# Third norm of three routed batches moved from VectorE to ScalarE, with the shift formed on GpSimd

## Chip, cores and metric

The kernel runs on one core of one Trainium2 chip. The metric is device time in microseconds of one execution: the median of the runs of a kernel. The profile shows one execution, taken by the hardware profiler.

## What is computed

A decoder layer on x, 4 batches of 512 positions by 128 channels: a mixer, cross attention with a ReLU feature map, and a mixture of 8 experts of which each position takes 2. Ahead of each part stands a layer norm without weights. The reference, cut to the parts around the change:

```python
def _layernorm(x, axis=-1, eps=1e-05):
    m = jnp.mean(x, axis=axis, keepdims=True)
    v = jnp.var(x, axis=axis, keepdims=True)
    return (x - m) / jnp.sqrt(v + eps)
...
x = x + _L0_attn_ref(_layernorm(x, axis=-1), ...)
x = x + _L0_xattn_ref(_layernorm(x, axis=-1), ctx_1024, ...)
x = x + _L0_ffn_ref(_layernorm(x, axis=-1), router_w, w_gate, w_up, w_down)
# in the last one: softmax of (normed x) @ router_w.T, top 2 of 8 experts,
# silu(gate) * up, down, and the sum of both experts by their shares
```

The third of these norms is the one that the change touches.

## The kernel before

A batch is four tiles of 128 positions by 128 channels (`TPB` = 4, `NB` = 4 batches). The state X stays in SBUF. Each engine has its own program in order, and the engines are tied by semaphores; the order is written out by hand.

The work goes through three phases: a first phase with the mixer and the keys of all batches, then four attention stages, one per batch, then the expert blocks. An attention stage has 16 heads (`H`). For each head PE makes the features (`features`, three matmuls of 512 columns, lines 246 to 248) into one of two banks; ACT applies relu to the bank (line 632) and a copy with a small bias that gives q (line 640 through the helper at line 548); PE makes the numerators from q (line 1156), three heads after the features (`LAG` = 3); DVE takes the reciprocal of the denominators (line 888) and adds the four weighted tiles to X (line 892, `weighted_sum`). The waits that tie a head: features of head h wait for relu of head h - 2, as there are two banks, and numerators for weighted sums two heads back, as the banks of num are used in turn.

While the stage of batch n runs, the batch before, m = n - 1, is normed and routed, so each engine's `attention(n, m)` has steps of the routing at fixed heads of its own program. Because of the lag, the last three heads of batch m are numerators at heads 0 to 2 of PE's stage n. DVE then makes the moments of batch m (`third_moments`, lines 895 to 901). GpSimd's `third_norm` (lines 486 to 496) adds the epsilon to the variance (line 489), waits until the scatters of the earlier batch have landed, forms rstd by a power (line 494), and copies the destinations into the rows (line 495). DVE's `third_norm` (lines 903 to 907) makes four tiles of normed rows, after its weighted sum of head 1 (`DVE_NORM` = 1). PE transposes the rows after its head 6 (`turn_rows`, line 1162), ACT copies the transposed tile out to y3T and makes the second copy of the rows after q of its head 6 (`turned_rows`, `second_rows`), and PE makes the router's logits after its head 7 (line 1168). DVE's softmax starts with the maximum of the logits (line 923), after its weighted sum of head 3; the rest of the routing follows at DVE's heads 4 to 7, and GpSimd's scatters at its heads 13 to 15. In the stage of batch 3 DVE also makes the table of the first 16 expert blocks.

The last batch has no attention stage beside it: its norm and routing stand among the first expert blocks, with the norm on DVE.

The semaphore `ln3_step` counts the steps of the third norm on GpSimd (two per batch), `y3_done` the normed tiles, `tb_full` the transposes.

Of the kernel before, what the change touches and what calls it, by code (L numbers as in the profile page):

```python
# [16 lines left out]
ALU = mybir.AluOpType  # L17
ACT = mybir.ActivationFunctionType
AX = mybir.AxisListType

P = 128
NB = 4
POS = 512
TPB = POS // P
# [32 lines left out]
def decoder_kernel(nc, x, ctxT, wuv, bu, bv, woaT, bo, coef, wk, wv, wq, wo, projT, router, wgu, wd,  # L57
                   out, xs, ys):
    with ExitStack() as ctx:
        def sb(name, shape, dt=F32, stack=ctx):  # L60
            return stack.enter_context(nc.sbuf_tensor(name, shape, dt))
# [5 lines left out]
        X = sb("X", [P, TILES, P])  # L67
# [12 lines left out]
        moments = sb("moments", [P, TILES, 2])  # L80
        moments_b = sb("moments_b", [P, TPB, 2])
        rstd = sb("rstd", [P, TPB])
        l_max = sb("l_max", [P, TPB])
        var_eps = sb("var_eps", [P, TPB])
        p_mhalf = sb("p_mhalf", [P, TILES])
# [48 lines left out]
        rows = sb("rows", [P, TOPK, TPB, ROW])  # L134
# [33 lines left out]
        with ExitStack() as second:  # L168
# [49 lines left out]
        ln3_stats, ln3_moments, ln3_step, y3_done, y3T_done, y3_twice = map(  # L218
            sem, ("ln3_stats", "ln3_moments", "ln3_step", "y3_done", "y3T_done", "y3_twice"))
# [16 lines left out]
        def t_job(kind, n):  # L236

            order = [("xn", 0)]
            for m in range(1, NB):
                order += [("xn", m), ("y2", m - 1)]  # L240
            order += [("y2", NB - 1)]
            return order.index((kind, n))
# [11 lines left out]
        def tile_of(n, t):  # L254

            return X[:, TPB * n + t, :] if isinstance(n, int) else \
                X[:, bass.ds(n * TPB + t, 1), :].rearrange("p a c -> p (a c)")
# [10 lines left out]
        PE_MIXER, PE_Y2, ACT_Y2, DVE_Y2, POOL_LN2 = 1, 6, 6, 3, 2  # L268
        POOL_NORM = 3
        SCATTER = (13, 13, 14, 15)  # L270
        DVE_NORM = 1
        DVE_ROUTE = (3, 4, 4, 4, 5, 5, 5, 6, 7, 7)
        ACT_Y3 = 6
        ACT_EXP = 8
# [8 lines left out]
        def wait_past(eng, semaphore, value):  # L283

            if not isinstance(value, int) or value > 0:
                eng.wait_ge(semaphore, value)
# [9 lines left out]
        def wait_alone(eng, semaphore, value):  # L296

            eng.wait_ge(semaphore, value)
            if not isinstance(value, int):
                eng.sem_inc(waits_passed, 1)  # L300
# [92 lines left out]
        def _(pool):  # L393
            g = nc.gpsimd
# [91 lines left out]
            def third_norm(m):  # L486

                wait_alone(pool, ln3_moments, m * TPB + TPB)
                g.tensor_scalar(var_eps[:, :], moments_b[:, :, 1], LN_EPS, None, ALU.add).then_inc(ln3_step, 1)

                if not isinstance(m, int) or m > 0:
                    wait_alone(pool, sent, m * 16 * TOPK * TPB)
                pool.wait_ge(ln3_step, m * 2 + 1)
                g.tensor_tensor(rstd[:, :], var_eps[:, :], p_mhalf[:, 0:TPB], ALU.pow).then_inc(ln3_step, 1)
                g.tensor_copy(rows[:, :, :, P].bitcast(I32),
                              batch4(dest, m).rearrange("p a k t -> p (a k) t")).then_inc(dest_done, 1)

            def batch4(t, m):
                return t[:, m:m + 1, :, :] if isinstance(m, int) else t[:, bass.ds(m, 1), :, :]
# [22 lines left out]
            def last_routing():  # L522
                third_norm(NB - 1)
# [13 lines left out]
        def _(act):  # L537
            a = nc.scalar
# [8 lines left out]
            def copy(dst, src, **kw):  # L547
                return a.activation(dst, src, ACT.Copy, **kw)  # L548
# [11 lines left out]
            def y2T_high(n):  # L560
                act.wait_ge(t_full, t_job("y2", n) + 1)
                copy(y2T_hi[:, n, :], t_bank).then_inc(y2T_hi_done, 1)
# [5 lines left out]
            for n in range(NB):  # L568
# [20 lines left out]
                for i in range(4):  # L589
# [3 lines left out]
                    dst, bias = (v_hist[:, n, i, :], bias_v) if i < 2 else (u_sb[:, i - 2, :], bias_u)  # L593
# [17 lines left out]
            act.wait_ge(ks_free, UNITS * NB)  # L611
            act.wait_ge(wq_lo_done, NG)

            def turned_rows(m):
                act.wait_ge(tb_full, m + 1)
                copy(y3T[:, :], t_bank).then_inc(y3T_done, 1)

            def second_rows(m):

                act.wait_ge(y3_done, m * TPB + TPB)  # L620
                copy(rows[:, 1, :, 0:P], rows[:, 0, :, 0:P]).then_inc(y3_twice, 1)

            def exponentials(m):
                act.wait_ge(route, m * ROUTE_STEPS + 3)
                a.activation(l_exp[:, :, :], l_sub[:, :, :], ACT.Exp).then_inc(exp_done, 1)

            def attention(n, m):
                for k in range(H):
                    f = n * H + k
                    act.wait_ge(z_full, f + 1)  # L630
                    wait_past(act, q_done, f - 1)
                    a.activation(relu_z[:, k % 2, :], z_bank[k % 2], ACT.Relu).then_inc(relu_done, 1)  # L632

                    wait_past(act, num_done, (f - 3) * TPB)
                    act.wait_ge(relu_done, f + 1)
                    if f == 0:
                        act.wait_ge(o_prod, NB)
                    copy(q[:, k % 4, :], relu_z[:, k % 2, :], bias=RELU_EPS).then_inc(q_done, 1)
                    if m is None and k == ACT_Y2:
                        y2T_high(NB - 1)  # L640
                    if m is not None and k == ACT_Y3:
                        turned_rows(m)
                        second_rows(m)
                    if m is not None and k == ACT_EXP:
                        exponentials(m)

            over_batches(act, attention, lambda: None)


# [22 lines left out]
        def _(dve):  # L672
# [52 lines left out]
            def residual(n):  # L725

                dve.wait_ge(o_full, n + 1)
                dve.wait_ge(biased, n + 1)
                part = X[:, TPB * n:TPB * (n + 1), :].rearrange("p t c -> p (t c)")
                v.tensor_tensor(part, part, o_bank, ALU.add).then_inc(o_free, 1)  # L730
                dve.wait_ge(o_free, n + 1)
                for t in range(TPB):
                    v.bn_stats(stats[:, t, :], X[:, TPB * n + t, :]).then_inc(ln2_stats, 1)
                dve.wait_ge(ln2_stats, TPB * (n + 1))
                for t in range(TPB):
                    v.bn_aggr(moments_b[:, t, :], stats[:, t, :]).then_inc(ln2_moments, 1)

            def second_norm(n):
                dve.wait_ge(ln2_step, 2 * (n + 1))
                for t in range(TPB):  # L740
                    v.tensor_scalar(y2[:, t, :], X[:, TPB * n + t, :], moments_b[:, t, 0:1], rstd[:, t:t + 1],
                                    ALU.subtract, ALU.mult).then_inc(y2_done, 1)

            def y2T_low(n):
                dve.wait_ge(y2T_hi_done, n + 1)
                lo(y2T_lo[:, n, :], t_bank, y2T_hi[:, n, :]).then_inc(t_free, 1)
# [148 lines left out]
            def third_moments(m):  # L895
                wait_alone(dve, att_done, m * H * TPB + H * TPB)
                for t in range(TPB):
                    v.bn_stats(stats[:, t, :], tile_of(m, t)).then_inc(ln3_stats, 1)
                wait_alone(dve, ln3_stats, m * TPB + TPB)
                for t in range(TPB):  # L900
                    v.bn_aggr(moments_b[:, t, :], stats[:, t, :]).then_inc(ln3_moments, 1)

            def third_norm(m):
                dve.wait_ge(ln3_step, m * 2 + 2)
                for t in range(TPB):
                    v.tensor_scalar(rows[:, 0, t, 0:P], tile_of(m, t), moments_b[:, t, 0:1], rstd[:, t:t + 1],
                                    ALU.subtract, ALU.mult).then_inc(y3_done, 1)
# [61 lines left out]
            def attention(n, m):  # L969
                if m is not None:  # L970
                    third_moments(m)
                    steps = list(zip(DVE_ROUTE, routing(m), strict=True))
                for k in range(H):
                    if m is None and k == 0:
                        residual(NB - 1)
                    weighted_sum(n, k)
                    if m is None and k == 0:
                        second_norm(NB - 1)
                    if m is None and k == DVE_Y2:
                        y2T_low(NB - 1)  # L980
                    if m is not None:
                        if k == DVE_NORM:
                            third_norm(m)
                        for at, step in steps:
                            if at == k:
                                step()
                        if n == NB - 1 and k >= H // 2:
                            i = 4 * (k - H // 2)
                            table_steps(0, EARLY, i, i + 4)
# [315 lines left out]
```

## Time and profile before

| | |
|---|---|
| median of 3 runs | 298.36 us (298.33 to 298.7) |
| the profiled execution, its own time | 296.72 us |
| its span, first to last instruction | 294.9 us |
| PE busy | 254.8 us, 86% of the span |
| DVE busy | 195.5 us, 66% |
| ACT busy | 169.3 us, 57% |
| POOL (GpSimd) busy | 124.4 us, 42% |
| mean granted TensorE clock | 0.966 of full speed |

Busy shares are means over phases with different limits, so a change in one stage is read in that stage. The time is the span and what lies around it. PE is TensorE's matmuls and PEld its weight loads, DVE is VectorE, ACT is ScalarE, POOL is GpSimd.

### The profile page before, as it was taken

The page shows a single profiled execution, that of the slowest core. Times are in us where ns is not written, and L with a number is a line of the kernel's source. Part 1 is how long each engine was busy: PE and PEld are TensorE (multiplying, and loading weights), DVE is VectorE, ACT ScalarE, POOL GpSimd, SP SyncE. Part 2 cuts the span into 40 slices and gives each one's busy share as a digit, 9 for nine tenths or more (in the row PEclk, how much of TensorE's full clock was granted, in tenths as well). Part 3 has the DMA queues.
Part 4 walks back from the last instruction along what each step waited for, and adds up shares of the span by engine and source line. Part 5 has one row for each costly group of instructions (what it writes and reads, how often), then busy time and mean ns, then how long its engine had stood idle before and what let it go on. Part 6 is the DMA issues. An engine that isn't in the chain of part 4 may idle for free.

```text
span 294.9 us, 5876 instructions
## 1 busy us (share of the span) xinstructions
PE 254.8 (86%) x1700; PEld 213.9 (73%) x1700; DVE 195.5 (66%) x743; ACT 169.3 (57%) x347; POOL 124.4 (42%) x181
## 2 busy tenths in 40 slices
PE   6999999989989999989998999863978999888700
PEld 2758676666879998879887988652978988888700
DVE  5768658486869889898889898898395222222206
ACT  1665564555687777757775777550565655555500
POOL 7459999451010001017301730171347777755610
PEclk9999999999999999999999999997799999999965
DMA  6999999920030000001000100013678778777348
GB/s 187 328 203 185 190 188 178 189 45 0 2 129 17 0 0 3 1 2 54 20 1 0 58 19 0 6 50 92 173 203 226 238 222 239 219 202 216 106 159 270
DMA packets 38448, 34.07 MB, mean 116 GB/s; under 512 B 3581, under 2 KB 31234, under 8 KB 38288
## 3 DMA queue, kind: packets, MB, share of 16 engines
q1 hardware_dynamic: 34384, 28.50, 42.9%
q0 software_dynamic: 2272, 4.24, 4.1%
q10 hardware_dynamic: 1760, 0.94, 1.2%
q8 instruction: 15, 0.25, 0.3%
q14 instruction: 17, 0.14, 0.2%
HBM read 19.80 MB, written 14.32 MB: 116 GB/s over the span
## 4 chain that ended last, share of the span: by engine, by line
PE 50%; DVE 23%; SPq 8%; issue 8%; DMA 7%; POOL 2%; ACT 1%; DVEq 0%; POOLq 0%
PE num L1156 13%; DVE X L892 8%; PE bank L1117 5%; PE num L1095 4%; PE bank L246 3%; PE bank L248 3%; PE bank L247 3%; PE bank L1020 3%; PE bank L1059 3%; SPq L372 2%; SPq L365 2%; PE num L246 2%; PE num L247 2%; PE num L248 2%; DMA xb<-dispatched 2%
## 5 line engine op out<-in xcount | busy, mean ns | idle before, releaser
L1156 PEld LDWEIGHTS num<-kvw_sb,q 128*128 128x128 f32 x512 | 65.6, 190 | 15.4 <-ACT q L548 6.5
L892 DVE SCALAR_TENSOR_TENSOR X<-num,rden,X 128x128 f32<-128x128 f32 x256 | 72.1, 344 | 7.0 <-DVE rden L888 0.5
L1156 PE MATMUL num<-kvw_sb,q 128*128 128x130 f32 x512 | 69.0, 278 | 5.7 <-DVE X L892 5.7
L509 POOL DMA_INDIRECT dispatched<-rows,slot_i x32 | 31.3, 979 | 56.7 <-DVE slot_i L965 48.2
L632 ACT ACTIVATE relu_z<-bank 128x512 f32<-128x512 f32 x64 | 38.1, 596 | 25.0 <-PE bank L248 24.6
L529 POOL DMA_INDIRECT expert_out<-yo,xb x39 | 38.0, 975 | 24.6 <-ACT yo L662 13.8
L999 DVE TENSOR_TENSOR hid<-bank,silu_g 128x256 f32<-128x256 f32 x39 | 16.5, 423 | 42.2 <-ACT silu_g L658 42.2
L1231 PE MATMUL bank<-xT,wgu_sb 128*128 128x128 f32 x312 | 42.6, 281 | 1.2 <-issue 1.2
L548 ACT ACTIVATE q<-relu_z 128x512 f32<-128x512 f32 x64 | 40.4, 632 | 5.6
L1231 PEld LDWEIGHTS bank<-xT,wgu_sb 128*128 128x128 f32 x312 | 39.0, 196 | 1.4 <-issue 1.4
L246 PE MATMUL bank<-y2T_hi,feat_hi 128*128 128x512 f32 x64 | 30.4, 475 | 0.1
L658 ACT ACTIVATE silu_g<-bank 128x256 f32<-128x256 f32 x39 | 14.9, 383 | 20.8 <-PE bank L1231 19.6
L1241 PE MATMUL num<-wd_sb,hid 128*128 x156 | 24.8, 281 | 1.5 <-ACT yo L662 0.6
L248 PE MATMUL bank<-y2T_hi,feat_lo 128*128 128x512 f32 x64 | 25.4, 396 | 0.0
L247 PE MATMUL bank<-y2T_lo,feat_hi 128*128 128x512 f32 x64 | 25.1, 393 | 0.0
L1241 PEld LDWEIGHTS num<-wd_sb,hid 128*128 128x128 f32 x156 | 20.5, 191 | 2.3 <-issue 2.3
L759 DVE TENSOR_SCALAR kp<-num 77x512 f32<-77x512 f32 x16 | 10.9, 681 | 14.0 <-PE num L248 13.9
L1223 PE MATMUL num<-ident,xb 128*128 128x128 f32 x39 | 12.0, 307 | 8.5 <-DMA xb<-dispatched 7.6
L1095 PEld LDWEIGHTS num<-vw,kp 77*128 77x128 f32 x128 | 16.8, 190 | 3.2 <-issue 1.9
L548 ACT ACTIVATE xT<-num 128x128 f32<-128x128 f32 x39 | 10.6, 272 | 13.9 <-PE num L1223 13.6
L548 ACT ACTIVATE vw<-num 77x512 f32<-77x512 f32 x16 | 9.5, 594 | 14.7 <-PE num L248 14.7
L662 ACT ACTIVATE yo<-num,xb 128x128 f32<-128x128 f32 x39 | 14.3, 367 | 5.9 <-PE num L1241 3.5
(181 smaller groups left out, 412.9 us busy)
## 6 DMA issues: line engine op xcount, KB each, us to landing
wgu_sb<-in_wgu SPq DMA_DIRECT2D x39, 256.0 KB, 3.1
dispatched<-pad_row SPq DMA_DIRECT2D x3, 2795.0 KB, 35.2
xb<-dispatched SPq DMA_DIRECT2D x39, 65.0 KB, 2.9
y_back<-expert_out SPq DMA_DIRECT2D x4, 512.0 KB, 4.9
wd_sb<-in_wd SPq DMA_DIRECT2D x1, 1024.0 KB, 4.8
out<-X SPq DMA_DIRECT2D x4, 256.0 KB, 2.4
X<-in_x SPq DMA_DIRECT2D x3, 256.0 KB, 6.2
expert_out<-yo,xb POOLq DMA_INDIRECT x39, 3.6
```

Source lines behind the costliest of these rows:

```text
L246: nc.tensor.matmul(ps, a_hi, b_hi, start=start, stop=False)
L247: nc.tensor.matmul(ps, a_hi, b_lo, start=False, stop=False)
L248: return nc.tensor.matmul(ps, a_lo, b_hi, start=False, stop=stop)
L509: g.indirect_dma_start(out=xs, out_offset=bass.IndirectOffsetOnAxis(ap=slot_i[:, t, k:k + 1], axis=0), in_=rows[:, k, t, :], in_offset=Non ...
L529: g.indirect_dma_start(out=ys, out_offset=bass.IndirectOffsetOnAxis(ap=xb[:, s % XRING, P:P + 1].bitcast(I32), axis=0), in_=yo[:, s % XRIN ...
L548: return a.activation(dst, src, ACT.Copy, **kw)
L632: a.activation(relu_z[:, k % 2, :], z_bank[k % 2], ACT.Relu).then_inc(relu_done, 1)
L892: v.scalar_tensor_tensor(tile_of(n, t), banks[:, t // 2, t % 2, 0:P], rden[:, h % 2, t:t + 1], tile_of(n, t), ALU.mult, ALU.add).then_inc( ...
L1095: last = nc.tensor.matmul(ks_bank[u % 2][:, HA * i:HA * (i + 1)], kp[:, (u // 2) % 2, M * h:M * (h + 1)], vw[:, (u // 2) % 2, h, :], start ...
L1156: nc.tensor.matmul(num[:, 2 * (h % 2) + t // 2, HA * (t % 2):HA * (t % 2 + 1)], q[:, h % 4, part], kvw_h, start=True, stop=True).then_inc( ...
L1231: last = nc.tensor.matmul(gu_bank[j % 2][:, part], wgu_sb[:, s % WRING, part], xT[:, j % 2, :], start=True, stop=True)
L1241: last = nc.tensor.matmul(dn_bank[j % 2][:, 0:P], hid[:, j % 2, part], one_expert(wd_sb[:, bass.ds(e, 1), part]), start=c == 0, stop=c == 1)
```

## The change

The norm of batches 0, 1 and 2 is applied by ACT instead of DVE, as an activation with a scale (rstd) and a bias (the shift, minus mean times rstd), one tile after q of each of the heads 2, 3, 4 and 5. GpSimd forms the shift in two steps after rstd. The norm of batch 3 stays on DVE.

```diff
+        shift = sb("shift", [P, TPB])
...
-        DVE_NORM = 1
+        ACT_NORM = (2, 3, 4, 5)
...
# GpSimd, third_norm(m)
-                pool.wait_ge(ln3_step, m * 2 + 1)
+                pool.wait_ge(ln3_step, m * 4 + 1)
                 g.tensor_tensor(rstd[:, :], var_eps[:, :], p_mhalf[:, 0:TPB], ALU.pow).then_inc(ln3_step, 1)
+                if m < NB - 1:
+                    pool.wait_ge(ln3_step, m * 4 + 2)
+                    g.tensor_tensor(shift[:, :], moments_b[:, :, 0], rstd[:, :], ALU.mult).then_inc(ln3_step, 1)
+                    pool.wait_ge(ln3_step, m * 4 + 3)
+                    g.tensor_scalar(shift[:, :], shift[:, :], -1.0, None, ALU.mult).then_inc(ln3_step, 1)
...
# ACT, new
+            def third_norm(m, t):
+                if t == 0:
+                    act.wait_ge(ln3_step, m * 4 + 4)
+                a.activation(rows[:, 0, t, 0:P], X[:, TPB * m + t, :], ACT.Identity, bias=shift[:, t:t + 1],
+                             scale=rstd[:, t:t + 1]).then_inc(y3_done, 1)
...
# ACT, attention(n, m), after q of head k
+                    if m is not None and k in ACT_NORM:
+                        third_norm(m, ACT_NORM.index(k))
...
# DVE, third_norm(m), now only for the last batch
-                dve.wait_ge(ln3_step, m * 2 + 2)
+                dve.wait_ge(ln3_step, m * 4 + 2)
...
# DVE, attention(n, m)
-                        if k == DVE_NORM:
-                            third_norm(m)
```

## Rows read from the trace of the kernel before

**Rows 1.** The page: shares of the chain that ended last, by engine.

```profile
PE 50%; DVE 23%; SPq 8%; issue 8%; DMA 7%; POOL 2%; ACT 1%; DVEq 0%; POOLq 0%
```

**Rows 2.** Who waited for whom, whole span: engine, line, releaser; us in total, times, longest.

```profile
PE num L1156 <- DVE X L892: 5.7, 11, 1.2
...
DVE l_max L923 <- PE bank L1168: 1.6, 4, 0.5
```

**Rows 3.** Timeline of the stage of batch 1: start, us, engine, instruction [idle before].

```profile
110.88 0.63 ACT L548 ACTIVATE q<-relu_z 128x512 f32<-128x512 f32 x1
...
112.40 0.47 PE L246 MATMUL bank<-y2T_hi,feat_hi 128*128 128x512 f32 x1
...
113.17 1.06 PE L1156 MATMUL num<-kvw_sb,q 128*128 128x130 f32 x8
...
113.91 0.23 POOL L489 TENSOR_SCALAR var_eps<-moments_b 128x4 f32<-128x4 f32 x1 [25.88 <-DVE moments_b L901]
...
113.99 0.48 PE L246 MATMUL bank<-y2T_hi,feat_hi 128*128 128x512 f32 x1
...
114.22 1.04 POOL L494 TENSOR_TENSOR rstd<-var_eps,p_mhalf 128x4 f32<-128x4 f32 x1
...
116.35 1.11 DVE L906 TENSOR_SCALAR rows<-X,moments_b,rstd 128x128 f32<-128x128 f32 x4
...
117.52 0.42 PEld L1020 LDWEIGHTS bank<-ident,rows 128*128 128x128 f32 x4 [0.23 <-DVE rows L906]
...
118.21 0.60 ACT L548 ACTIVATE y3T<-bank 128x512 f32<-128x512 f32 x1 [0.27 <-PE bank L1020]
...
118.70 0.62 ACT L548 ACTIVATE rows<-rows 128x512 f32<-128x512 f32 x1
...
119.22 0.59 ACT L632 ACTIVATE relu_z<-bank 128x512 f32<-128x512 f32 x1
...
119.48 0.97 PEld L1168 LDWEIGHTS bank<-router_sb,y3T 128*128 128x128 f32 x8
...
119.91 0.63 ACT L548 ACTIVATE q<-relu_z 128x512 f32<-128x512 f32 x1
...
120.59 0.19 DVE L923 TENSOR_REDUCE l_max<-bank 128x4 f32<-128x32 f32 x1 [0.48 <-PE bank L1168]
```

**Rows 4.** Timeline of the stage of batch 2.

```profile
143.62 1.05 POOL L494 TENSOR_TENSOR rstd<-var_eps,p_mhalf 128x4 f32<-128x4 f32 x1
...
146.85 0.42 PEld L1020 LDWEIGHTS bank<-ident,rows 128*128 128x128 f32 x4 [0.24 <-DVE rows L906]
```

**Rows 5.** Groups of ACT by form: count, busy us, mean ns, idle before.

```profile
L662 ACT ACTIVATE yo<-num,xb 128x128 f32<-128x128 f32 x39 | 14.3, 367 | 5.9 <-PE num L1241 3.5
...
L548 ACT ACTIVATE xT<-num 128x128 f32<-128x128 f32 x39 | 10.6, 272 | 13.9 <-PE num L1223 13.6
...
L594 ACT ACTIVATE v_hist<-bank,bias_v 128x512 f32<-128x512 f32 x8 | 5.5, 687 | 7.1 <-PE bank L1117 7.0
```

**Rows 6.** Timeline of the first phase: GpSimd's products, and DVE beside a long one.

```profile
22.67 0.20 POOL L441 TENSOR_TENSOR ln<-moments,ln 128x4 f32<-128x4 f32 x1
...
22.95 0.23 POOL L442 TENSOR_SCALAR ln<-ln 128x4 f32<-128x4 f32 x1
...
42.28 1.40 DVE L772 SCALAR_TENSOR_TENSOR acc<-v_hist,coef_sb,acc 128x512 f32<-128x512 f32 x2
...
42.48 1.27 POOL L436 TENSOR_TENSOR ln<-ln 128x4 f32<-128x4 f32 x1
```

**Rows 7.** Windows at the end of attention: busy of each engine, then PEclk, DMA.

```profile
202.00:203.40 1.40, 0.00 (x1) 0.00 (x0) 1.36 (x8) 0.00 (x0) 0.00 (x0) 1.00 0.02 3
...
203.40:210.30 6.90, 4.19 (x18) 3.61 (x19) 4.02 (x19) 1.32 (x4) 1.44 (x3) 0.51 0.65 180
```

**Rows 8.** Timeline of PE in the first expert blocks.

```profile
206.65 1.91 PE L1231 MATMUL bank<-xT,wgu_sb 128*128 128x128 f32 x8
...
212.37 1.06 PE L1231 MATMUL bank<-xT,wgu_sb 128*128 128x128 f32 x8
```

## Prediction, made before the changed kernel was run

> **What bounds the kernel now.** I read the chain of work that ended last first. Half of it is PE and a quarter DVE [rows 1], and through the attention stages it is PE's numerators and transposes, with DVE's weighted sums in the middle of a stage. The change touches three stages, attention of batches 1, 2 and 3, in which batches 0, 1 and 2 are routed; so I took the first of them instruction by instruction [rows 3].
>
> The reader should see three things there. First, PE runs a head in 1.59 us (features at 112.40 and 113.99), without a gap. Second, the third norm is late: its moments follow the last head of the batch before, whose numerators PE does only at head 2 of the new stage. GpSimd starts on the variance at 113.91 and on its root at 114.22, and DVE's four norms run 116.35 to 117.46. PE's transposes, in its order after head 6, start at 117.52, after a wait of 0.23. Third, ACT keeps step with PE: it has finished q of head 2 at 111.51, and then does one head each 1.59 us.
>
> DVE is behind PE's numerators at that point, yet at the logits it stands idle: 0.48 here, 1.6 us over the four batches [rows 2, 3]. It has caught up there, and whatever DVE saves ahead of the logits ends in that wait.
>
> **The change part by part.** *Removed:* four DVE norms per batch, 1.11 us a batch [rows 3], 3.3 us in all. They leave DVE ahead of a point where it waits for PE's logits, so I count their gain as nothing but the 0.23 that PE waits for them, which is inside the sum below. The cover is that wait of 0.3 to 0.5 us and the new stall; where neither held, the 1.11 us would be the ceiling.
>
> *Added on GpSimd:* two products of 128x4. The same pair stands in the first norm: 0.20 and 0.23, 0.28 from start to start [rows 6]. With the gap of 0.08 that follows the variance step [rows 3], the shift is ready at 114.22 + 1.04 + 0.08 + 0.28 + 0.23 = 115.85. I take 0.05 for the signal to ACT, about what passes between DVE's last norm and PE's transposes (117.46 to 117.52): ACT starts at S = 115.90. Behind the products on POOL stands only the copy of the destinations, wanted only by the scatters, at head 13. In the other two stages the root stands behind the wait for the earlier scatters; those scatters hang on the earlier logits and move with them, so I take the root at its old distance.
>
> The nearest rows do not agree on the product: a small product took 1.27 us beside DVE's convolution, which reads two operands from SBUF [rows 6]. Two such products would add 2 x (1.27 - 0.22) = 2.1 us a stage. I take the short value, since DVE is doing weighted sums here, beside which the root kept its 1.04. The Trainium skill (GPSIMD Engine Reference, Specifications) says that GpSimd and VectorE share SBUF interfaces and contend when a DVE instruction has two SBUF inputs; the weighted sums take one operand from PSUM, so by that rule the sum keeps the short value.
>
> *Added on ACT:* four activations 128x128, each with two per-partition operands. A copy of that shape with none is 0.272, with a scale from SBUF 0.367; a Silu of 128x512 with a bias from SBUF is 0.687 against 0.60 for a copy of the size [rows 3, 5]. So 0.272 + 0.095 + 0.09 = 0.457, and 0.03 for a source in SBUF (0.62 against 0.60): 0.49. One activation starts 0.10 before the one ahead ends (0.62 long, 0.52 to the next start), so a norm costs 0.39 of ACT's time. Bounds: 0.27, as if pointers were free, and 0.69, the Silu.
>
> *The new wait, and what is queued behind it.* ACT reaches the first norm at 111.5, after q of head 2, and stands until S: 4.4 us. Behind it stand relu and q of heads 3 onward. PE's features have two banks, so features of head 5 need relu of head 3. PE ends the numerators of head 1 at 113.17 + 1.06 = 114.23 and then has nothing: relu of head 3 ends at S + 0.39 + 0.60, so features of head 5 start at S + 1.04 = 116.94 instead of 113.99. That is 2.95 us late, with PE idle for 2.7.
>
> Then ACT sets the pace. A head costs it 0.69 (relu to q) + 0.53 (q to norm) + 0.39 = 1.61, as slow as PE. The fourth norm starts at S + 3 x 1.61 = S + 4.83 and ends at S + 5.32. PE, held to relu of head 4 (S + 2.60), starts features of head 6 at S + 2.65; numerators of head 3 follow 0.77 later and end at S + 4.48. So PE waits again, 0.9 us, and its transposes start at S + 0.06 + 5.32 = S + 5.38 = 121.28, against 117.52: **3.76 us later**.
>
> After the transposes the old order comes back. Logits start 1.96 after the transposes (119.48), that is at S + 7.34; ACT, which first does relu and q of head 6, has y3T by about S + 7.1. So the logits move with the transposes, DVE idles longer before them, and the routing behind them is the serial DVE work it was. In the second stage the root starts at 143.62 and the transposes at 146.85, 3.23 apart [rows 4]; the third stage has the same 3.23. New distance: 1.68 from root to S, and 5.38, = 7.06; so 3.83 each.
>
> Sum: 3.76 + 3.83 + 3.83 = **11.4 us**. The routing of batch 3 keeps its DVE norm. From stage 3 to the end all hangs on DVE's table, the scatters and the expert blocks, which wait for this chain and for no fixed time, so nothing absorbs it. The profiled execution, span 294.9 and time 296.72, becomes 308.1; the median of the runs is 298.36, 1.64 above it, and becomes 309.8.
>
> **The rivals.** *The clock falls in the stalls.* At the end of attention, PE lay idle from 202.00, after thin work, and the granted clock went from 1.00 to 0.5 (the lower of its two levels, 1.2 GHz), and was 0.51 from 203.40 to 210.30 [rows 7]; eight matmuls took 1.91 us there and 1.06 after [rows 8], 1.8 times. The new stalls, 2.7 us and 0.9, lie in full work instead, which speaks against it. If it falls, PE's 3.4 us from features of head 5 to the end of numerators of head 3 become 6.2: the transposes start at S + 7.2, 1.9 later; of a part of that time, ACT's 0.9 wait covers the first half. So 0.6 to 1.9 a stage, 310.4 to 315.5; with a fall in each at the middle, 313.6. [...]
>
> *Given back.* PE waits 5.7 us for weighted sums in 11 places, most behind the logits [rows 2]. If DVE's arrears there come from before the logits, the freed 1.11 us and the stall shrink them, at most to 309.8 - 5.7 = 304.1. Against: the idle DVE at the logits.
>
> *Faster.* It turns on one point: the shift must be there by 113.99 - 1.04 = 112.95, when relu of head 3 is still in time. Then PE doesn't stall, and DVE's 3.3 us might come off, 295.0. The shift's inputs come only from GpSimd's work at 113.91, after PE's own numerators of head 15, so it misses by 2.9 us; the norm would have to be taken by ACT a head or two later than I read.
>
> *No change.* ACT's wait is spent in slack, since ACT is idle for 0.27 of each head's 1.59 (relu and q take 0.69 + 0.63). It would need features that don't depend on relu two heads back; the buffers say otherwise. 298.4.
>
> **How the numbers follow.** Forecast 0.56, clock 0.28, given back 0.08, faster 0.05, no change 0.03. Bounds of the costs: with norms at 0.27, ACT's last norm ends at S + 4.5, 0.85 earlier a stage, so 307.2; with 0.69, 0.2 more per norm, 0.8 a stage, so 312.2; slow products, 316, are the far end that I leave out. The range 306.8 to 313.8 takes in the first two and the clock's middle case; faster, no change and given back, and the worst of the clock, stay outside. About 0.2% is what a measurement of this kernel can tell: faster 0.05, same 0.03, slower 0.92.
>
> **What would show it.** In each of the three stages: ACT idle some 4.4 us ahead of its first norm, named as waiting for GpSimd's shift; norms of 0.46 to 0.49; PE idle about 2.7 us ahead of features of head 5, for relu; a second wait of 0.9 ahead of the transposes; DVE's wait for logits grown to 2 us or more; clock at 1.00. It is wrong if PE runs on through the wait, if the transposes come within 2 us of their old place, if the granted clock dips, or if PE's waits for weighted sums shrink.

## The result and the profile after

The changed kernel takes 312.04 us (median of 10 runs) against 298.92 for the kernel before beside it: ratio 1.0427, 95% interval 1.039 to 1.0463, which is 12.8 us of 298.92 (11.7 to 13.8). The ratio leaves out one run in a slower state, of 315.34 us. The profiled execution took 312.18 us, its span 310.1.

The stage of batch 1 in the changed kernel, to set beside [rows 3] (timeline; line 247 is the old 246, 1168 the old 1156, 1032 the old 1020):

```profile
114.50 1.04 POOL L495 TENSOR_TENSOR rstd<-var_eps,p_mhalf 128x4 f32<-128x4 f32 x1
...
115.61 0.20 POOL L498 TENSOR_TENSOR shift<-moments_b,rstd 128x4 f32<-128x4 f32 x1
115.90 0.25 POOL L500 TENSOR_SCALAR shift<-shift 128x4 f32<-128x4 f32 x1
...
116.18 0.49 ACT L623 ACTIVATE rows<-X,shift,rstd 128x128 f32<-128x128 f32 x1 [4.39 <-POOL shift L500]
116.58 0.58 ACT L644 ACTIVATE relu_z<-bank 128x512 f32<-128x512 f32 x1
...
117.21 0.50 PE L247 MATMUL bank<-y2T_hi,feat_hi 128*128 128x512 f32 x1 [2.70 <-ACT relu_z L644]
...
118.14 1.94 PE L1168 MATMUL num<-kvw_sb,q 128*128 128x130 f32 x8
...
120.96 0.48 ACT L623 ACTIVATE rows<-X,shift,rstd 128x128 f32<-128x128 f32 x1
...
121.98 0.47 PEld L1032 LDWEIGHTS bank<-ident,rows 128*128 128x128 f32 x4
```

ACT stands 4.39 us, named as waiting for the shift. PE stands 2.70 behind it, named as waiting for relu. The transposes come 121.98 - 114.50 = 7.48 us after the root (GpSimd's power step, `rstd`), where it was 3.30. The numerators of head 2 at 118.14 took 1.94 us in place of 1.05: that goes with the granted clock, to which I come below. In the stage of batch 3 the clock held; I call it the clean one (timeline):

```profile
181.75 1.04 POOL L495 TENSOR_TENSOR rstd<-var_eps,p_mhalf 128x4 f32<-128x4 f32 x1
...
183.44 0.49 ACT L623 ACTIVATE rows<-X,shift,rstd 128x128 f32<-128x128 f32 x1 [4.46 <-POOL shift L500]
...
184.47 0.50 PE L247 MATMUL bank<-y2T_hi,feat_hi 128*128 128x512 f32 x1 [2.78 <-ACT relu_z L644]
...
188.22 0.48 ACT L623 ACTIVATE rows<-X,shift,rstd 128x128 f32<-128x128 f32 x1
...
188.75 0.42 PEld L1032 LDWEIGHTS bank<-ident,rows 128*128 128x128 f32 x4 [1.03 <-ACT rows L623]
...
191.83 0.19 DVE L937 TENSOR_REDUCE l_max<-bank 128x4 f32<-128x32 f32 x1 [2.46 <-PE bank L1180]
```

Here the transposes wait for the fourth norm, 1.03 by their weight loads; 7.00 us from root to transposes. DVE then waits 2.46 for the logits, where it was 0.49; in the first two stages, where it had first waited for slow numerators, it is 1.40 and 1.41.

The granted clock in the two stages, from ACT's release to the transposes (windows: length, busy time of PE, PEld, DVE, ACT, POOL, then the clock):

```profile
114.40:117.20 2.80, 0.10 (x1) 0.00 (x0) 2.21 (x9) 0.97 (x2) 1.64 (x5) 1.00 0.01 3
117.20:121.90 4.70, 4.69 (x21) 4.24 (x22) 1.31 (x5) 4.47 (x9) 0.00 (x0) 0.64 0.00 0
...
184.40:188.80 4.40, 3.50 (x23) 3.04 (x23) 2.05 (x9) 4.12 (x10) 0.00 (x0) 1.00 0.01 2
```

In the first stage the clock was 0.64 in the mean behind the stall, part of it at the lower of the two levels (1.2 GHz), and PE was busy throughout; in the third it stayed at 1.00. The stage of batch 2 is like the first (0.64 behind the stall, 7.51 us from root to transposes).

Who waited for whom, over the whole span:

```profile
ACT rows L623 <- POOL shift L500: 13.3, 3, 4.5
...
PE bank L247 <- ACT relu_z L644: 8.3, 3, 2.8
...
PE num L1168 <- DVE X L906: 5.7, 11, 1.2
DVE l_max L937 <- PE bank L1180: 5.7, 4, 2.5
```

The new waits are the first two. DVE's wait for the logits rose from 1.6 to 5.7; PE's waits for weighted sums are the 5.7 in 11 places that they were [rows 2]. The durations of the new instructions (ns min/median/max, first and last start):

```profile
L623 ACT ACTIVATE rows<-X,shift,rstd x12: 477/479/493, 116.2 to 188.2; 128x128 f32<-128x128 f32 x12
L498 POOL TENSOR_TENSOR shift<-moments_b,rstd x3: 200/200/204, 115.6 to 182.9; 128x4 f32<-128x4 f32 x3
L500 POOL TENSOR_SCALAR shift<-shift x3: 242/247/247, 115.9 to 183.2; 128x4 f32<-128x4 f32 x3
```

To keep the stages apart from what follows, I measure from the first root to the root of the last batch. The last ones, before and after (timelines):

```profile
206.52 1.04 POOL L494 TENSOR_TENSOR rstd<-var_eps,p_mhalf 128x4 f32<-128x4 f32 x1
...
218.93 1.04 POOL L495 TENSOR_TENSOR rstd<-var_eps,p_mhalf 128x4 f32<-128x4 f32 x1
```

Before, 114.22 to 206.52, 92.30 us; after, 114.50 to 218.93, 104.43: **12.1 us more**, within the interval of the runs. The profiled spans differ by 15.2; of the other 3.1, 0.3 lie ahead of the first root and 2.8 behind the last (88.4 us before, 91.2 after). No edit touches that last part, and over the profiles below it is anything from 89.6 to 92.6, with the norm on DVE as on ACT, so I don't count it to the change. What sets it stays open.

### The profile page after: what moved, and what is told of

It reads as the page before. It is cut to its first block, busy times and chain, and to the rows that moved or that the text cites. A ratio compares the mean times of both kernels' runs of the same rounds, so it can differ in the third digit from the quotient of the medians.

```text
span 310.1 us, 5882 instructions
## 1 busy us (share of the span) xinstructions
PE 259.9 (84%) x1700; PEld 218.1 (70%) x1700; DVE 192.9 (62%) x731; ACT 173.3 (56%) x359; POOL 125.6 (40%) x187
## 4 chain that ended last, share of the span: by engine, by line
PE 49%; DVE 22%; DMA 8%; issue 7%; SPq 7%; POOL 3%; ACT 3%; DVEq 0%; POOLq 0%; ACTq 0%
PE num L1168 12%; DVE X L906 8%; PE bank L1129 5%; PE num L1107 3%; PE bank L1243 3%; PE bank L247 3%; PE bank L249 3%; PE bank L248 3%; DMA xb<-dispatched 3%; PE bank L1071 2%; PE num L247 2%; SPq L373 2%; PE bank L1032 2%; PE num L249 2%; PE num L248 2%
## 5 line engine op out<-in xcount | busy, mean ns | idle before, releaser
L1168 PEld LDWEIGHTS num<-kvw_sb,q 128*128 128x128 f32 x512 | 68.7, 197 | 14.8 <-ACT q L554 5.9
L1168 PE MATMUL num<-kvw_sb,q 128*128 128x130 f32 x512 | 71.5, 284 | 5.7 <-DVE X L906 5.7
L247 PE MATMUL bank<-y2T_hi,feat_hi 128*128 128x512 f32 x64 | 31.1, 486 | 8.4 <-ACT relu_z L644 8.3
L902 DVE RECIPROCAL rden<-num 128x4 f32<-128x4 f32 x64 | 11.2, 175 | 14.2 <-PE num L1168 14.1
L247 PEld LDWEIGHTS bank<-y2T_hi,feat_hi 128*128 128x128 f32 x64 | 12.5, 195 | 9.3 <-ACT relu_z L644 8.9
```

The lines of the kernel that those rows point to most:

```text
L247: nc.tensor.matmul(ps, a_hi, b_hi, start=start, stop=False)
L1168: nc.tensor.matmul(num[:, 2 * (h % 2) + t // 2, HA * (t % 2):HA * (t % 2 + 1)], q[:, h % 4, part], kvw_h, start=True, stop=True).then_inc( ...
```

## Experiments

Each ratio is to the kernel before, run on the same chip; "stages" is the distance from the first root to the last, beside 92.30 before and 104.43 after.

**1. The wait alone.** Norm on DVE as before, shift on GpSimd as in the changed kernel, and on ACT only the wait. The edit is against the changed kernel:

```diff
-        ACT_NORM = (2, 3, 4, 5)
+        DVE_NORM = 1
+        ACT_WAIT = 2
...
-                    if m is not None and k in ACT_NORM:
-                        third_norm(m, ACT_NORM.index(k))
+                    if m is not None and k == ACT_WAIT:
+                        act.wait_ge(ln3_step, m * 4 + 4)
...
+                        if k == DVE_NORM:
+                            third_norm(m)
```

> The norm goes back to DVE after its head 1, and GpSimd still forms the shift; ACT applies nothing, it only waits for the shift after q of head 2. Theory (ACT's wait is what costs): relu of head 3 starts 1.7 us after the root as in the changed kernel, features of head 5 some 0.4 earlier than there as no norm stands ahead of relu, and from then on PE runs at its own pace; the transposes come 5.8 us after the root in place of 3.2 to 3.3, so about 2.5 us a stage, 7.6 in all, ratio about 1.025, and up to 1.04 if the granted clock falls in the stalls, as no wait of PE for norms is left to cover that. Rival (ACT's norms are what costs, by their length): ratio 1.000, no wait of PE for relu.

Measured: ratio 1.0292 (1.0244 to 1.0341), stages 102.26. From root to transposes 7.10, 5.51 and 7.12 us, where 5.8 was expected without a fall of the clock. The stage of batch 2 (timeline), and the clock of the second and the third (windows):

```profile
150.02 0.60 ACT L645 ACTIVATE relu_z<-bank 128x512 f32<-128x512 f32 x1 [4.47 <-POOL shift L501]
...
150.67 0.50 PE L247 MATMUL bank<-y2T_hi,feat_hi 128*128 128x512 f32 x1 [2.42 <-ACT relu_z L645]
...
153.83 0.25 PEld L1035 LDWEIGHTS bank<-ident,rows 128*128 128x128 f32 x2
```

```profile
150.60:153.90 3.30, 3.23 (x22) 2.99 (x23) 1.78 (x8) 3.03 (x7) 0.00 (x0) 1.00 0.01 2
...
182.30:187.20 4.90, 4.88 (x22) 4.46 (x23) 2.16 (x9) 4.09 (x7) 0.00 (x0) 0.65 0.00 0
```

Without a fall of the clock the wait alone costs 5.51 - 3.23 = 2.28 us a stage; with a fall it is 1.6 more: PE runs behind the stall without a pause that could take the loss up (busy 4.88 of 4.90 us in the third stage). The rival (the work, not the wait) falls.

**2. The work alone.** The kernel before, and four activations of the norms' shape at the norms' places, on constants, with no wait. They are extra; nothing uses them.

```diff
+                    if m is not None and k in ACT_WORK:
+                        t = ACT_WORK.index(k)
+                        a.activation(y2[:, t, :], bias_o[:, :], ACT.Identity, bias=p_mhalf[:, t:t + 1], scale=p_mhalf[:, t:t + 1])
```

> The kernel before, with four activations of 128x128 with two per-partition operands added on ACT, one after q of each of the heads 2 to 5 of the three stages; they read constants, wait for nothing, and what they write is not used. Theory (the wait costs, not the work): a head takes ACT 1.6 us, as long as PE's head, so ACT falls behind by less than 0.1 us; ratio 0.998 to 1.003. Rival (the work): twelve times 0.48 us lands on the path, 5.8 us, ratio 1.019.

Measured: ratio 0.9987 (0.9954 to 1.0021), stages 92.29, against 92.30: nothing. One head of ACT there (timeline):

```profile
113.02 0.63 ACT L549 ACTIVATE q<-relu_z 128x512 f32<-128x512 f32 x1
113.56 0.48 ACT L644 ACTIVATE y<-bias_o,p_mhalf 128x128 f32<-128x128 f32 x1
113.94 0.58 ACT L633 ACTIVATE relu_z<-bank 128x512 f32<-128x512 f32 x1
```

From q to the next relu it is 0.92, relu to q 0.68: 1.60 us a head, PE's pace. Alone, the work is free. It is not free behind the wait: the clean stage of the changed kernel is 7.00, experiment 1 without a fall 5.51, so the norms behind the wait add 1.5 us. That this is ACT's pace, at which it can make up nothing, is the prediction's sum and not tested by itself.

**3. The norms where the shift is ready.** All four after head 4, and the two copies after head 5.

```diff
-        ACT_NORM = (2, 3, 4, 5)
+        ACT_NORM = (4, 4, 4, 4)
...
-        ACT_Y3 = 6
+        ACT_Y3 = 5
...
-                    if m is not None and k in ACT_NORM:
-                        third_norm(m, ACT_NORM.index(k))
+                    for t in range(TPB):
+                        if m is not None and k == ACT_NORM[t]:
+                            third_norm(m, t)
```

> The changed kernel with all four norms after q of head 4, and ACT's copies of the transposed tile and of the rows after q of head 5 instead of 6. Theory: ACT then waits some 1.2 us for the shift, at a point where PE has banks to go on with; the four norms end 1.7 us after the shift, the transposes come 3.4 us after the root against 3.2 to 3.3 before, the logits at about their old place; ratio 0.999 to 1.004. Rival 1 (a wait on ACT costs its length wherever it stands): 3.6 us, ratio 1.012. Rival 2 (the DVE time set free is worth something once the stall is gone): up to 3.3 us, ratio 0.989 to 0.995, with shorter waits of PE for weighted sums behind the logits.

Measured: ratio 1.0081 (1.0048 to 1.0114), stages 94.23, so 1.9 us remain of 12.1. The theory's range ended at 1.004; the mechanism held and its size was off. Timeline of the stage of batch 1:

```profile
116.41 1.65 ACT L623 ACTIVATE rows<-X,shift,rstd 128x128 f32<-128x128 f32 x4 [1.21 <-POOL shift L500]
...
118.11 0.42 PEld L1033 LDWEIGHTS bank<-ident,rows 128*128 128x128 f32 x4 [0.32 <-ACT rows L623]
...
123.80 0.21 ACT L637 ACTIVATE l_exp<-l_sub 128x32 f32<-128x32 f32 x1
...
124.04 0.18 DVE L943 TENSOR_REDUCE l_sum<-l_exp 128x4 f32<-128x32 f32 x1 [1.03 <-ACT l_exp L637]
```

ACT waits 1.21 and PE does not wait for relu at all; root to transposes is 3.39. What I had not counted is ACT's lateness after it: it is still behind when its exponentials are due, and DVE waits 1.03 for them where it waited 0.53. PE's first ranking matmul comes 6.40 after the maximum instead of 5.91 (120.59 [rows 3] to 126.50). Before, and in this run (timelines):

```profile
122.85 0.18 DVE L928 TENSOR_REDUCE l_sum<-l_exp 128x4 f32<-128x32 f32 x1 [0.53 <-ACT l_exp L625]
...
126.50 0.19 PE L1175 MATMUL bank<-taken,before 128*128 128x32 bf16 x1 [0.53 <-DVE taken L948]
```

```profile
121.28 0.19 DVE L938 TENSOR_REDUCE l_max<-bank 128x4 f32<-128x32 f32 x1 [1.70 <-PE bank L1181]
...
127.68 0.19 PE L1188 MATMUL bank<-taken,before 128*128 128x32 bf16 x1 [0.53 <-DVE taken L963]
```

That is 0.5 in each of the three stages; with the 0.1 to 0.2 by which the transposes are later (3.39, 3.40 and 3.39 after the root, against 3.30, 3.23 and 3.23) it makes the 1.9.

**4. PE kept busy in the stall.** The changed kernel with nine matmuls into a free bank, placed behind the numerators of head 1; nothing reads what they write.

```diff
+                    if m is not None and k == PE_FILL:        # PE_FILL, FILLERS = 4, 9
+                        for _ in range(FILLERS):
+                            nc.tensor.matmul(t_bank, feat_hi[:, 0:M], batch(y2T_hi, n), start=True, stop=True)
```

> The changed kernel with nine matmuls more on PE, of 512 columns, after the numerators of head 1 of the three stages, into a bank that is free there; nothing reads what they write. They take about 2.1 to 2.3 of the 2.7 us that PE lies idle. Theory (the granted clock fell in two stages because of PE's idle time, and cost 0.5 us each): the clock stays at 1.00 in the three stages, the transposes come 7.0 us after the root in all three, as in the third stage of the changed kernel's profile, and the stages give 11.3 us over the kernel before, ratio about 1.038. Rival (the falls have another cause, or cost nothing): one or more stages still show a clock below 1.00 after the stall and 7.5 us, ratio as the changed kernel's 1.043 or above.

Measured: ratio 1.0396 (1.0346 to 1.0446), stages 103.36; root to transposes 6.99, 7.01, 6.99. PE in the first stage (timeline) and the clock behind the stall (windows):

```profile
115.90 2.30 PE L1209 MATMUL bank<-y2T_hi,feat_hi 128*128 128x512 f32 x9
118.85 0.50 PE L247 MATMUL bank<-y2T_hi,feat_hi 128*128 128x512 f32 x1 [0.65 <-ACT relu_z L645]
```

```profile
118.90:123.20 4.30, 3.45 (x23) 3.01 (x24) 2.09 (x9) 4.12 (x9) 0.00 (x0) 1.00 0.00 0
```

With PE idle for 0.65 to 0.73 in place of 2.7 to 2.8 the clock stayed at 1.00 in all three stages, and the two profiles price the two falls of the changed kernel: 104.43 - 103.36 = 1.1 us. By the times of the runs alone, 1.0396 and 1.0427 have overlapping intervals, so there this price isn't shown. The clock is seen in them by itself: the mean granted clock over the span, median of the runs, is 0.964 for the kernel before, 0.950 for the changed kernel and 0.961 with the filling matmuls.

**5. One head later.** The changed kernel with `ACT_NORM = (3, 4, 5, 5)` and the loop over tiles of experiment 3.

```diff
-        ACT_NORM = (2, 3, 4, 5)
+        ACT_NORM = (3, 4, 5, 5)
```

> The changed kernel with the norms one head later, after q of heads 3, 4, 5 and 5. Theory: ACT's wait for the shift shrinks by one head of PE, from 4.4 to 2.8 us, relu of head 4 is what PE's features of head 6 wait for, 1.3 us in place of 2.7, and the fourth norm ends 4.1 us after the shift; the transposes come 5.8 us after the root, 2.6 us a stage over the kernel before, 7.7 in all, ratio about 1.026. Rival (the length of ACT's wait does not matter, only that norms stand ahead of relu and q): 7.0 to 7.5 us from root to transposes, ratio near 1.04.

Measured: ratio 1.0268 (1.0224 to 1.0312), stages 99.80; root to transposes 5.80, 5.80, 5.79. ACT's wait in the first stage (timeline):

```profile
117.00 0.49 ACT L623 ACTIVATE rows<-X,shift,rstd 128x128 f32<-128x128 f32 x1 [2.81 <-POOL shift L500]
```

Asking one head later saves 1.2 us a stage, 5.80 in place of 7.00. All four norms after head 4, with ACT's copies a head earlier as well (experiment 3), leave 3.39.

**6. A later shift.** Experiment 4 with two more steps on GpSimd between the shift and its signal; they multiply by one.

```diff
-                    g.tensor_scalar(shift[:, :], shift[:, :], -1.0, None, ALU.mult).then_inc(ln3_step, 1)
+                    g.tensor_scalar(shift[:, :], shift[:, :], -1.0, None, ALU.mult).then_inc(pool_extra, 1)
+                    for i in range(2):
+                        pool.wait_ge(pool_extra, m * 3 + i + 1)
+                        ins = g.tensor_scalar(shift[:, :], shift[:, :], 1.0, None, ALU.mult)
+                        ins.then_inc(ln3_step if i else pool_extra, 1)
+                        if i:
+                            pool.sem_inc(pool_extra, 1)
```

> The kernel with the nine filling matmuls, and two more steps of 128x4 on GpSimd between the shift and its signal to ACT. Theory: the shift is ready 0.6 us later (two steps of 0.23 to 0.25 and their gaps of 0.06 to 0.08) and everything behind it moves one for one: 7.6 us from root to transposes in each stage in place of 7.0. Rival (some of it is slack): less than 7.3.

Measured in a single run (312.56 us, so without a ratio): 7.60, 7.61 and 7.59 from root to transposes, stages 105.13, 1.77 more than experiment 4. The first stage (timeline):

```profile
116.61 0.53 POOL L505 TENSOR_SCALAR shift<-shift 128x4 f32<-128x4 f32 x2
...
122.48 0.42 PEld L1040 LDWEIGHTS bank<-ident,rows 128*128 128x128 f32 x4 [1.03 <-ACT rows L631]
```

The path through GpSimd, ACT and PE has no slack: 0.6 a stage added there is 0.6 a stage at the end.

**7 and 8. Can the freed DVE time be used?** The kernel before (7) and the kernel of experiment 3 (8), each with the softmax begun one head later on DVE and the exponentials one head earlier on ACT.

```diff
-        DVE_ROUTE = (3, 4, 4, 4, 5, 5, 5, 6, 7, 7)
+        DVE_ROUTE = (4, 4, 4, 4, 5, 5, 5, 6, 7, 7)
...
-        ACT_EXP = 8
+        ACT_EXP = 7
```

> The kernel before, with the norm on DVE as it was; ACT takes the exponentials after q of head 7 instead of 8, and DVE begins the softmax after its weighted sum of head 4 instead of 3. Theory: DVE does a weighted sum in place of its wait of 0.5 us for the logits, and its wait of 0.5 for the exponentials goes, so PE's waits for weighted sums and for the ranks behind the logits shrink by 0.5 to 1 us a stage; ratio 0.990 to 0.998. Rival (those waits come from later steps): 1.000.

> The kernel with the four norms after q of head 4 on ACT, with the same two moves as the run before it on the list: exponentials after head 7, softmax begun after the weighted sum of head 4. Theory: DVE, free of the norm, has its weighted sum of head 4 done when the logits come, and the ranks are ready when PE asks for them; ratio to the kernel before 0.985 to 0.995, and below that of the run with the norm on DVE by 0.3% or more. Rival (DVE time ahead of the logits is worth nothing in either order): no better than the run with the norm on DVE.

Measured: 7 has ratio 0.9959 (0.9924 to 0.9993), stages 90.05; 8 has 0.9971 (0.9929 to 1.0013), stages 90.71. DVE around the logits in 7, the norm on DVE (timeline):

```profile
120.53 1.12 DVE L892 SCALAR_TENSOR_TENSOR X<-num,rden,X 128x128 f32<-128x128 f32 x4
121.58 0.18 DVE L923 TENSOR_REDUCE l_max<-bank 128x4 f32<-128x32 f32 x1
...
122.27 0.19 DVE L928 TENSOR_REDUCE l_sum<-l_exp 128x4 f32<-128x32 f32 x1 [0.29 <-ACT l_exp L625]
```

and in 8, the norm on ACT:

```profile
120.60 0.18 DVE L903 RECIPROCAL rden<-num 128x4 f32<-128x4 f32 x1 [0.91 <-PE num L1169]
...
121.25 1.13 DVE L907 SCALAR_TENSOR_TENSOR X<-num,rden,X 128x128 f32<-128x128 f32 x4 [0.47 <-DVE rden L903]
122.30 0.18 DVE L938 TENSOR_REDUCE l_max<-bank 128x4 f32<-128x32 f32 x1
```

In 7 DVE goes from the weighted sum of head 4 straight into the maximum, without the wait for the logits, and waits 0.29 instead of 0.53 for the exponentials; PE's waits for weighted sums fall from 5.7 to 4.2. In 8 the 1.1 us set free turn into waits again, now for the numerators of head 4 (0.91) and ahead of the weighted sum (0.47). So experiment 7 is 0.4% faster than the kernel before (0.1 to 0.8%), and of all that ran it has the shortest stages; whether 8 differs from 7, or from the kernel before, the runs don't tell. The theory that the freed time would give 0.3% on top isn't borne out.

## Why the prediction was right, and where a step missed

- *The wait that replaces the norm.* As put: ACT 4.4 us (4.39 to 4.47), PE 2.7 (2.70, 2.81 and 2.78), named by shift and relu. Experiment 1 has the wait without the norms and most of the loss; experiment 2 the norms without the wait and none.
- *The sum in a stage.* Clean stage: S 1.69 after the root (1.68 predicted), the fourth norm's end at S + 5.26 (5.32), PE's second wait 1.03 by weight loads (0.9), transposes 7.00 (7.06). A norm asked for one head later (experiment 5, 5.80 as expected) and a shift 0.6 later (experiment 6) move it as the sum has it.
- *The norm's price.* 0.49 predicted, 0.48 measured. The Trainium skill (ScalarE: Activation LUTs, What ACT_TABLE_LOAD costs) gives 186 ns + 0.833 per element and 93 for each pointer operand, an estimate of 0.479 for this shape; the trace agrees with 0.479.
- *The products.* 0.20 and 0.25 beside DVE's weighted sums; the slow value of [rows 6] did not come. The trace agrees with the rule of the Trainium skill on SBUF interfaces (GPSIMD Engine Reference, Specifications) that the prediction weighed: beside a DVE instruction with an operand in PSUM, the product kept 0.20 in all three stages.
- *The step that missed: "clock at 1.00".* The likeliest case had the clock hold, as the stalls lie in full work, and named a dip as a sign of being wrong. It fell in two of three stages of the profiled execution, 0.64 in the mean behind the stall. Two things that it expected in every stage, PE's second wait and a wait of 2 us or more for the logits, came only in the third, where the clock held. A stage with a fall took 7.48 or 7.51, 0.5 more, below the 0.6 to 1.9 that the rival gave: PE's loss went partly into its second wait, ahead of the transposes, which shows in the third stage and not in those two. The rival and the forecast are therefore each half true: 11.4 was predicted without falls and experiment 4 measured 11.1 without them; with two falls, at 1.1 together, the stages are the 12.1 longer.
- *Given back* falls: PE's waits for weighted sums are 5.7 us in 11 places in both profiles. DVE was idle at the logits before, and idles longer now; its waits for numerators rose as well, from 3.1 us to 14.1.
- *Faster* falls by its own point: ACT waited for the shift in every stage. In experiment 3, where ACT asks two heads later, PE's wait for relu is gone, but no gain came, as DVE's saved time stands ahead of a wait.

The forecast of 309.8 is 11.4 over its 298.36, a ratio of 1.038; the runs have 1.0427 and 12.8, and 11.4 lies just below the 11.7 at which their interval begins. The falls of the clock, which the likeliest case left out, are 1.1 us in the profiled execution (experiment 4). That is about the difference, but the interval is too wide for the times to show it. So the mechanism and the clean stage came out as put; the term that failed is the clock, which the sum had at nothing.

## What to carry to other kernels

Before a step goes to an idler engine, ask when its input is ready, and what that engine's queue holds behind it. ACT was idle enough to do the norms for nothing (experiment 2), and the same norms cost 12 us because it stood in front of them for an input that came almost three heads later (4.4 us, at 1.6 a head). The relieved engine matters only where it ends a wait; DVE waited for logits soon after, so its 1.1 us a stage bought nothing in any placement tried.

## What the runs showed of the hardware

Short stalls in full work can cost the clock. PE's idle stretches of 2.3 to 2.8 us were followed by a lower granted clock in four of six stages (the changed kernel and experiment 1). Their length doesn't tell which: behind 2.70, 2.81, 2.32 and 2.39 us it fell, behind 2.78 and 2.42 it held. Behind shorter ones, at most 0.85 in experiment 4 and 1.34 in experiments 5 and 6, it held in all nine stages. A fall cost 0.5 us where PE had a later wait to lose it in, and 1.6 where it had none. The Trainium skill (TensorE: Matmul & The Clock Gate, HAM oscillation) describes a kernel whose bursts of matmuls are parted by waits for DMA and each start at the lower clock again. Those waits are longer than the stalls here; the trace agrees with it in four stages, as in the first of the changed kernel with 1.00 through the stall and 0.64 in the mean behind it, and not in the other two.
